# Transposing the heads' normalised output with the DMA crossbar instead of TensorE

### Which function is being tuned?

```python
def _L0_attn_ref(x, Wq, Wk, Wv, Wg, Wo, gamma, beta):
    q = (x @ Wq.T).reshape(b, l, H, K) * K ** (-0.5)
    k = (x @ Wk.T).reshape(b, l, H, K)
    v = (x @ Wv.T).reshape(b, l, H, V)
    g = jax.nn.log_sigmoid(x @ Wg.T).reshape(b, l, H, K)
    # S = S * exp(g_t) + k_t v_t ; y_t = q_t S
    y, final_state = _gla_recurrence(q, k, v, g)
    y = y.reshape(b, l, d)
    return _layernorm(y, gamma, beta) @ Wo.T

x = x + 0.5 * _L0_ffn_ref(_layernorm(x), L0_ffn_weight)
x = x + _L0_attn_ref(_layernorm(x), Wq, Wk, Wv, Wg, Wo, gamma, beta)
x = x + 0.5 * _L0_ffn_ref(_layernorm(x), L0_ffn_weight)
```

### What does the change do?

For the groups g = 1 to 6, y's four normalised tiles are transposed by DMA: two crossings behind the sync queue's load for which P1(g+1) block 0 is done, two behind the next load. ScalarE then applies gamma and beta in place in `xT`, one instruction for each tile and 128-column block (64 a group), the last eight behind the next norm's rstd. P4(g) waits for each tile's scaling at its first four groups. In all groups the last scores, the last four recurrence steps and y's normalisation come one group k sooner. Groups 0 and 7 keep the turns on TensorE.

```diff
         def crossed(kind, g):
-            return (kind in "AL" and g >= 2) or (kind == "C" and g < NSL - 1)
+            return (kind in "AL" and g >= 2) or (kind == "C" and g < NSL - 1) or (kind == "Y" and 0 < g < NSL - 1)
...
         def turns_of_y(g, k):
+            if crossed("Y", g):
+                return ()
...
             def crossings(done):
...
+                if kind == "P1" and g > 0 and crossed("Y", g - 1) and b <= 1:
+                    cross("Y", g - 1, 2 * b)
+                    cross("Y", g - 1, 2 * b + 1)
...
             def fat(phase, kind, after=None):
...
-                            e.wait_ge(*XT[t].of(kind, g))
+                            e.wait_ge(*(SD.of("gb", g, t) if kind == "Y" else XT[t].of(kind, g)))
...
             def tail(g, k):          # TensorE
-                if k == 1:
+                if k == 0:
                     post(g, H - 1)
-                if 2 <= k <= 5:
-                    step(g, 3, k - 2)
+                if 1 <= k <= 4:
+                    step(g, 3, k - 1)
...
             def tail(g, k):          # VectorE
-                if k == 1:
-                    scores(g, H - 1)
-                if 2 <= k <= 5:
-                    state(g, 3, k - 2)
-                if k == 2:
-                    y_moments(g, 2, 3)
-                if 3 <= k <= 6:
-                    y_moments(g, 3, k - 3)
-                if k == 6:
+                if k == 0:
+                    scores(g, H - 1)
+                if 1 <= k <= 4:
+                    state(g, 3, k - 1)
+                if k == 1:
+                    y_moments(g, 2, 3)
+                if 2 <= k <= 5:
+                    y_moments(g, 3, k - 2)
+                if k == 5:
                     finish("Y", g)
                     normalise("Y", g, y_tile)
...
             def tail(g, k):          # ScalarE
-                if 2 <= k <= 5:
-                    y_out(g, 3, k - 2)
-                if k == 6:
+                if 1 <= k <= 4:
+                    y_out(g, 3, k - 1)
+                if k == 5:
                     rstd("Y", g)
...
+            def scaled(g, t, blocks):
+                dst = xTof(g)
+                e.wait_ge(*XT[t].of("Y", g))
+                for ic in blocks:
+                    cs = slice(ic * SLAB + t * 128, ic * SLAB + (t + 1) * 128)
+                    e.activation(dst[:, cs], dst[:, cs], ACTF.Identity, bias=bet[:, ic:ic + 1],
+                                 scale=gam[:, ic:ic + 1]).then_inc(*SD.up("gb", g, t))
...
                 for k in range(16):
                     tail(g, k)
+                if crossed("Y", g):
+                    for t in range(3):
+                        scaled(g, t, range(NB))
+                    scaled(g, 3, range(8))
                 rstd("L", g + 1)
+                if crossed("Y", g):
+                    scaled(g, 3, range(8, NB))
```

More of the change, by code:

```diff
@@ L1094, in tail @@
             def tail(g, k):
-                if k == 1 and not keys_crossed(g):
+                if k == 0 and not keys_crossed(g):
                     keys_turned(g, H - 1)
-                if 2 <= k <= 5:
-                    y_out(g, 3, k - 2)
-                if k == 6:
+                if 1 <= k <= 4:
+                    y_out(g, 3, k - 1)
+                if k == 5:
                     rstd("Y", g)
```

### Where does the old version spend its time?

One profiled execution on the slowest core, in us unless ns is written; L12 is line 12 of the kernel. 1 busy time (PEld: TensorE's weight loads), 2 busy tenths in 40 slices (PEclk: granted clock), 3 DMA queues, 4 the chain that ended last, 5 costly groups with the idle time before them and its releaser, 6 DMA issues.

```text
span 3431.2 us, 48546 instructions; the slowest of 8 cores (3415.1 to 3431.2 us)
## 1 busy us (share of the span) xinstructions
PE 3299.2 (96%) x17762; PEld 1588.8 (46%) x17762; DVE 2019.6 (59%) x3783; ACT 691.1 (20%) x1185; POOL 49.8 (1%) x94
## 2 busy tenths in 40 slices
PE   1788999999999999999999999999999999999999
PEld 0334454445544454445544445444554445444544
DVE  5626757367672666637664475826767376636663
ACT  4312321022100221112211122002211022112210
POOL 0000000000000000000000000000000000000000
PEclk9899999999999999999999999999999999999999
DMA  7899969698666656577566665666666755554543
GB/s 223 184 227 199 207 191 245 217 216 207 186 204 188 187 167 197 182 205 183 178 186 197 181 183 177 189 203 179 189 181 189 202 176 183 158 167 160 165 178 135
DMA packets 288568, 649.33 MB, mean 189 GB/s; under 512 B 226784, under 2 KB 226816, under 8 KB 250448
## 3 DMA queue, kind: packets, MB, share of 16 engines
q1 hardware_dynamic: 276032, 568.38, 53.5%
q0 software_dynamic: 12304, 77.85, 14.4%
HBM read 585.35 MB, written 83.89 MB: 195 GB/s over the span
## 4 chain that ended last, share of the span: by engine, by line
PE 89%; DMA 8%; DVE 1%; issue 1%; SPq 0%; ACT 0%; DVEq 0%; POOLq 0%; ACTq 0%; POOL 0%
PE pj L529 50%; PE pj L620 34%; DMA ring<-wh 4%; DMA ring<-wv 1%; DMA fw<-fw 1%; PE pT L506 1%; DMA s_h<-ring 1%; PE pP L594 1%; PE pY L604 1%; PE pA L573 1%; PE pY L607 1%; SPq L365 0%; DVE ring L774 0%; PE pA L575 0%; DMA ring<-s_h 0%
## 5 line engine op out<-in xcount | busy, mean ns | idle before, releaser
L529 PE MATMUL pj<-ring,xT 128*128 128x512 bf16 x8000 | 1753.0, 380 | 16.8 <-DVE ring L774 9.6
L620 PE MATMUL pj<-xT,ring 128*128 128x512 bf16 x6144 | 1372.6, 381 | 29.9 <-DMA ring<-wh 23.0
L529 PEld LDWEIGHTS pj<-ring,xT 128*128 128x128 f16 (+1 forms) x8000 | 778.8, 98 | 938.1 <-issue 26.7
L620 PEld LDWEIGHTS pj<-xT,ring 128*128 128x128 bf16 x6144 | 591.4, 98 | 715.5 <-issue 46.9
L788 DVE TENSOR_TENSOR_SCAN Cs<-rest_s,lsg 128x512 f32<-128x512 bf16 x128 | 156.6, 1224 | 304.2 <-ACT lsg L1074 303.2
L987 DVE SCALAR_TENSOR_TENSOR ost<-pj,coC,res 128x512 f32<-128x512 f32 x112 | 84.0, 750 | 387.8 <-PE pj L529 387.8
L1071 ACT ACTIVATE lsg<-pj 128x512 f32<-128x512 f32 x128 | 76.5, 597 | 744.6 <-PE pj L620 737.9
L782 DVE SCALAR_TENSOR_TENSOR res<-pj,coA,res 128x512 bf16<-128x512 f32 x128 | 95.8, 748 | 172.9 <-PE pj L529 170.6
L1064 ACT CAST vy<-pY 128x512 bf16<-128x512 f32 x128 | 75.0, 586 | 436.7 <-PE pY L607 408.9
L829 DVE TENSOR_TENSOR qt<-pj,E 128x512 bf16<-128x512 f32 x128 | 88.4, 691 | 108.3 <-PE pj L620 108.3
L1108 ACT CAST vy<-pj 128x512 bf16<-128x512 f32 x128 | 74.9, 585 | 351.4 <-PE pj L529 351.4
(11 more groups left out here) (121 smaller groups left out, 1966.3 us busy)
## 6 DMA issues: line engine op xcount, KB each, us to landing
ring<-s_h SPq DMA_DIRECT2D x108, 1536.0 KB, 8.2
ring<-s_f SPq DMA_DIRECT2D x60, 2048.0 KB, 9.0
ring<-s_v SPq DMA_DIRECT2D x28, 2048.0 KB, 8.4
ring<-s_o SPq DMA_DIRECT2D x28, 2048.0 KB, 8.6
out<-ost SPq DMA_DIRECT2D x128, 256.0 KB, 3.9
ring<-wh POOLq DMA_DIRECT2D x20, 1536.0 KB, 22.0
s_h<-ring SPq DMA_DIRECT2D x16, 1536.0 KB, 20.3
fw<-fw SPq DMA_DIRECT2D x16, 1024.0 KB, 37.8
```

The lines of the kernel that those rows point to most:

```text
L529: return e.matmul(bank(phase, k)[:], xt[:, ic * SLAB + t * 128:ic * SLAB + (t + 1) * 128], buf(n)[:, ic * 512:(ic + 1) * 512], start=ic == ...
L620: mm = e.matmul(bank(phase, 3 * h + j)[:], buf(n)[:, ic * 384 + j * 128:ic * 384 + (j + 1) * 128], xt[:, ic * SLAB:(ic + 1) * SLAB], start ...
```

### How long did it take before?

| | |
|---|---|
| time, 3 runs | median 3436.3 us (3429.38 to 4004.59) |
| the profiled execution | 3432.75 us, span 3431.2 us (core 7, the slowest; cores 3415.1 to 3431.2 us) |
| granted TensorE clock | 0.991 to 0.993 |
| TensorE busy | 3299.2 us (96%) |
| VectorE, ScalarE, GpSimd busy | 59%, 20%, 1% |
| sync queue's DMA, share of 16 engines | 53.5%, 568.38 MB |
| chain that ended last | PE 89%, DMA 8%, the transposes of L506 1% |

### What did the forecast say?

TensorE, busy 96% of the span, was taken to set the time: 3436 - 22 for the turns removed + 1 for small waits = 3415 us. Range 3405 to 3433 us, 8 times in 10.

### What happened to the run time?

The kernel now needs 0.69% less time.

The changed kernel took 3411.23 us (median of 4, lowest 3407.89), the kernel before in the same runs 3436.16 us: a ratio of 0.9931, 95% interval 0.9913 to 0.9949, or 23.7 us less (17.5 to 29.9). The medians, here and beside the experiments, are over all executions; the ratios and intervals leave out those in which the cores of one die ran at a lower granted clock. The profiled execution took 3413.42 us, with a span of 3411.9 us on core 6 (before: 3432.75 and 3431.2 us on core 7).

What follows compares the result with a forecast made beforehand.

Steps and rivals of the forecast that it cites:

- The price of a turn: P1 on TensorE: eight transposes cost 0.46 us, pitch 3.91 against 3.45 us; 48 of them removed save 22 us.
- The earlier steps: Last recurrence steps moved one group sooner: they cost TensorE the same; normalised tiles start coming out near 1705.
- The first two crossings: Sync queue, no weight load under way: each should issue as fast as the one that took 4.31 us.
- The output weights: Sync queue: first output weights' load moves from 1708 to perhaps 1713; the stage needing them begins at 1735.
- Scaling: 64 small ScalarE instructions a group: over in time, the last half behind the next norm without holding it.
- The 1 us set aside for waits: Whole kernel: 1 us given back for small waits, added to the forecast time.
- The strongest way to the other side: Sync queue: crossings delay output weights, first two output units some 14 us late in each of six groups, giving 3498 us.

### Why was the prediction right?

The forecast was 3415 us; 3411.23 us was measured, and the change is 23.7 us (17.5 to 29.9) by the ratio. The main cause is the one named: TensorE no longer spends 0.45 us on each of 48 turns of eight transposes. The stretch from the last head to the first value tile shrank from 128.97 to 125.39 us in a typical group, 21.15 us over the six groups; with the same number of transposes, whose results nobody reads, added to the changed kernel, it was 128.97 us again and the time that of the kernel before (ratio 0.9999, interval 0.9988 to 1.0010).

- **The price of a turn** was read as the difference of two pitches, 3.91 less 3.45 us = 0.46 us, times 48 = 22 us. Measured: 21.15 us in the six stretches, 0.44 us each. This step carried the forecast. It works because TensorE has no idle time there (before, it was busy for all 2160.6 us from the first of these stretches to the end of the last): what leaves its order leaves the time.
- **The earlier steps cost and bring nothing.** With the turns put back and the steps left a group sooner, the kernel took as long as before (ratio 1.0002, interval 0.9992 to 1.0013). With the crossings kept and the steps a group later again, the gain stayed (ratio 0.9934, interval 0.9910 to 0.9958), with 1.0 us of waits over the six groups.
- **The first two crossings** were sized wrongly, without harm. The argument was that no weight load is under way, so that each would issue on the sync queue in about 4.3 us; they took 11.36 us together, 1.49 us for the first and 9.78 us for the second. The step that failed is that only weight loads were looked for: the next input's four tiles are fetched by GpSimd's queue from the last recurrence step on, and while the two crossings issued its packets took 67.9% of the DMA engines' time. In group 6, where no input is left to fetch, the same two crossings issued in 4.95 us.
- **The output weights**, which the sync queue loads behind these two crossings, were expected to be issued 5 us later than before; P1, the next group's first FFN, starts at 1677.12 us before and 1672.08 us after, and counted from there the issue moved from 31 to 39 us, 8 us later. They still landed 8.7 us after their issue, at 1720.2 us, 10 us before P4, the output projection, began near 1730.5. So neither this miss nor the crossings' length reached TensorE.
- **Scaling** was said to be over in time, with its last half tile behind the next norm and not holding it. The 56 blocks ahead of that norm held its rstd by 0.3 us, and no stretch shows it. The 1 us set aside for waits was not needed.
- **The strongest way to the other side** was that crossings pile up ahead of the output weights in the sync queue, for 84 us in the six groups. With every crossing of y done twice, one execution took 3432.91 us beside 3427.73 to 3432.02 us of the kernel before, the gain given back and no more, and the output weights were not what came last: the late scaling held the next norm's rstd on ScalarE, that held VectorE's normalising, and TensorE waited 2.65 to 3.85 us in each of five groups for a bank. So the crossings had slack, but the edge lies in ScalarE's and VectorE's order.

23.7 us were measured where the six stretches give 21.15. From the start of the first to the end of the last, the changed kernel took 2139.17 us on every core and the kernel before 2160.60 us: 21.4 us is what the change is worth there. What is ahead of it differs by 16 to 20 us between the cores of one execution (it ends at 840.35 to 856.50 us before, at 838.80 to 858.61 us after), and the median of the slowest core carries that: beside the experiments the kernel before took 3427.73 to 3432.02 us, and not 3436. From the 3436 us that the forecast began with, the mechanism alone leads to 3414.6 us; that the measured median lies within 4 us of the forecast's 3415 is in part luck.

What stays open: why the start is uneven was not looked into. Whether the last eight blocks of scaling had to stand behind the next norm was not tried.

The Trainium skill, "VectorE: DVE Perf Modes", section "Rules for kernel authors", advises TensorE for a 128x128 transpose where a PSUM destination will do, and the DMA crossbar otherwise. In this kernel a PSUM destination did, and the crossbar was better by 21 us, since TensorE was the bottleneck and the DMA had room; the measurement decides. Transpose for transpose TensorE is the quicker here too: 0.45 us for eight, against 4.2 us at the least for the sixteen of a crossing.

### What carries over to other kernels?

Where an engine has no idle time, price an instruction by the pitch of what surrounds it, with and without, and not by its record: eight transposes of 0.22 us each cost 0.45 us. Work moved to a slower path is free as long as its slack holds, so lay out the order of every queue that the work now goes through, other queues' transfers included: the first to run out here was not the DMA but an in-order engine on which the next norm stood behind the moved work. An experiment that doubles the moved work finds that edge.

### What did the runs show of the hardware?

A crossing's time on the sync queue is not its own. Behind a 2 MB weight load one took 7.98 us in the kernel before and 8.22 us with the crossings doubled. Beside the input loads of another queue the first of two took 1.49 us, and the second, behind it, 9.78 us; without those loads the two took 1.32 and 3.53 us. With the crossings doubled, the others of each four took 1.5 to 3.2 us in group 3.

ScalarE's scaling of one 128x128 block took 478 ns by its record and 0.39 us from one to the next, against 774 ns for the 512 columns, read from PSUM, of an instruction of before; by these two a fixed cost dominates, and four times as many instructions made it 25 us a group where it was 12 us. The Trainium skill, "ScalarE: Activation LUTs", section "What ACT_TABLE_LOAD costs", gives 186 ns, 93 ns for each of two pointer operands and 0.833 ns a column, with 93 ns of overlap between neighbours. That makes 479 and 386 ns here, as an estimate, and the trace agrees (478 and 390 ns).

A short wait of TensorE cost more than the wait. With the crossings doubled, TensorE waited 2.65 us in g = 3 and the stretch from the last head to the first value tile grew by 4.5 us. The stretches of that trace (us, busy time of PE, PEld, DVE, ACT and POOL, then PEclk, the granted clock, the DMA share and GB/s):

```profile
1735.00:1742.00 7.00, 7.00 (x34) 3.09 (x32) 0.94 (x2) 6.91 (x21) 0.00 (x0) 1.00 1.05 367
1742.00:1745.00 3.00, 0.35 (x3) 0.13 (x2) 2.90 (x5) 1.97 (x6) 0.00 (x0) 0.99 1.05 311
1745.00:1750.00 5.00, 5.00 (x16) 1.90 (x15) 4.79 (x9) 0.00 (x0) 0.00 (x0) 0.66 1.07 267
1750.00:1755.00 5.00, 5.00 (x25) 2.26 (x24) 4.82 (x8) 0.00 (x0) 0.00 (x0) 1.00 0.80 273
```

Behind the wait the granted clock is 0.66 on the mean of 5 us, so TensorE ran at 1.2 GHz for a part of it and at 2.4 GHz for the rest; it did 16 matmuls there, and 25 in the next 5 us. That is 0.34 x 5 = 1.7 us on top of the wait, 4.35 of the 4.5 us. Over the five groups that waited, the waits came to 17.9 us and the stretches grew by 29.6 us.
